# A new order for the ramp of an attention and feed-forward kernel: statistics, q, k, mask rows by ScalarE, and other turns for the small jobs

### What is the reference?

```python
x = x + cross_attention(layernorm(x), ctx, mask, mask)   # x: 16 x 256 x 512, 16 heads of 16
x = x + ffn(layernorm(x))                                # 512 -> 1376 -> 512
# attention, per head: q = Wq x + bq, k = Wk ctx + bk, v = Wv ctx + bv
dot  = einsum('bhdt,bhds->bhts', q, k) / sqrt(16)
mask = target_mask[:, :, :, None] * source_mask[:, :, None, :]
dot  = mask * dot - (1 - mask) * 1e6
out  = einsum('bhts,bhds->bhdt', softmax(dot) * mask, v)
# ffn: w = lut[idx] (16 entries) for gate, up and down; h = silu(x Wg) * (x Wu); h Wd
```

### What does the change do?

The ramp gets a new order: VectorE does the table's picks and weights, then the statistics, then the masks; q is projected before k and stacked first; k's second half comes straight after. The mask rows are loaded from ScalarE's queue and copied in two parts; their stores to memory go from SyncE's queue to GpSimd's. The diagonals are made by ScalarE, and the second half of v is projected in turn 3. Steps 8 to 24 are spread over turns 0 to 12. The DMAs of the maxima, but for the first, are sent by ScalarE. The second batch's q, k and v halves move from turns 4, 7 and 9 to 9, 11 and 13. A look runs in every turn from 2 to 62, five turns having two. Fewer zero matmuls run at the start (26 for 32), and four more run behind the first k stack.

```diff
-FIRST_GROUPS = 6
+FIRST_GROUPS = 4
...
-WARM = 32
+WARM, KEEP = 26, 4
...
-LEAD = 11
+LEAD = 12
...
-FIRST_STEPS = ((8,), (9,), (10, 11), (12, 13), (14, 15))
-NEXT_JOBS = {4: "v", 7: "q", 9: "k", 19: "v", 23: "q", 25: "k"}
-MAX_TURNS = (5, 13, 21, 29)
-
-LOOK_TURN = [1 + n * (B * TURNS - 3) // (LOOKS - 1) for n in range(LOOKS)]
+FIRST_STEPS = ((8,), (9,), (10,), (11, 12), (13, 14), (15,), (16,), (17,), (18, 19), (20,), (21,), (22,), (23, 24))
+EARLY = 6
+V_LATE = 3
+NEXT_JOBS = {9: "q", 11: "k", 13: "v", 19: "v", 23: "q", 25: "k"}
+MAX_TURNS = ((6, 13, 20, 28), (4, 12, 20))
+
+TWICE = (46, 50, 54, 58, 60)
+LOOK_TURN = sorted(TWICE + tuple(range(2, 63)))
...
     steps = [("step", 0, n) for n in range(QTURNS)]
-    stacks = [(name, 0, s) for s in range(2) for name in ("ks", "qs")]
-    return [("mask", 0, 0), ("k", 0, 0), ("q", 0, 0)] + stacks[0:2] + steps + [("max", 0, 0)] + stacks[2:4]
+    return ([("q", 0, 0), ("k", 0, 0), ("qs", 0, 0), ("ks", 0, 0)] + steps
+            + [("ks", 0, 1), ("max", 0, 0), ("qs", 0, 1), ("mask", 0, 0)])
...
-    if m in MAX_TURNS and not (last and m == MAX_TURNS[-1]):
-        s = MAX_TURNS.index(m) + 1
+    if m in MAX_TURNS[b]:
+        s = MAX_TURNS[b].index(m) + 1
         made.append(("max", b + s // 4, s % 4))
+    if b == 0 and m == V_LATE:
+        made.append(("v", 0, 1))
     if m in NEXT_JOBS and not last:
         made.append((NEXT_JOBS[m], b + 1, m // (TURNS // 2)))
     return made
...
+HELD = [("k", 0, 1), ("v", 0, 0), ("q", 0, 1)]
 RING = FIRST + [e for b in range(B) for m in range(TURNS) for e in entries_of(b, m)]
 PLACE = {e: i for i, e in enumerate(RING)}
...
 
-    return LOOK_TURN[2 * k - 3] + 1 + t if k > 1 else t
+    return (LOOK_TURN[2 * k - 3] + 1 + t) if k > 1 else 1 + k + k * t
 
...
         if e in HELD:
-            return (ps_t[:, 0, :], ps_t[:, 1, :], ps_j[:], ps_o[:])[HELD.index(e)]
+            return (ps_t[:, 0, :], ps_j[:], ps_t[:, 1, :])[HELD.index(e)]
         at = 2 * (PLACE[e] % RINGS)
...
 
+    def load_weight(eng, name, half):
+
+        w_sb, of = {"q": (wq_sb, wq), "k": (wk_sb, wk)}[name]
+        cols = slice(half * P, (half + 1) * P)
+        eng.dma_start(w_sb[:, :, cols], of[:, cols].rearrange("(p k) o -> p k o", p=P)
+                      ).then_inc(weight_in[(name, half)], 16)
+
+    def max_rows(eng, n):
+
+        half, g2 = n % 4 // 2, n % 2
+        drained(eng, ("max", n // 4, n % 4))
+        for part in range(2):
+            eng.dma_start(qs[MAXROW + 4 * part:P:64, half, 2 * g2:2 * g2 + 2, :],
+                          mt[:, g2, part, :]).then_inc(max_in if n else max0_in, 16)
+
     with nc.Block() as block:
 
...
             def load_context(b, par):
+                sp.dma_start(mb[:, par, :], mask[bass.ds(b, 1), 0, :].to_broadcast([P, T])).then_inc(mb_in, 16)
                 sp.dma_start(cm[:], ctx[bass.ds(b, 1), :, :].rearrange("o (p t) f -> p (o t) f", p=P)
                              ).then_inc(ctx_in, 16)
-                sp.dma_start(mb[:, par, :], mask[bass.ds(b, 1), 0, :].to_broadcast([P, T])).then_inc(mb_in, 16)
 
             def stack(b, s, readers):
...
                 half, g2 = ((s - 1) % 4) // 2, (s - 1) % 2
+                if 4 * b + s == 1:
...
 
-            def max_rows(n, half, g2):
-
-                drained(sp, ("max", n // 4, n % 4))
-                for part in range(2):
-                    sp.dma_start(qs[MAXROW + 4 * part:P:64, half, 2 * g2:2 * g2 + 2, :],
-                                 mt[:, g2, part, :]).then_inc(max_in, 16)
-
             load_rows(0)
+            load_weight(sp, "q", 0)
             load_context(0, 0)
-            sp.wait_ge(mparts_rdy, 1)
-            sp.wait_ge(blank_out, 16)
-            for b in range(B):
-                sp.dma_start(mask_rows[b, 1, :, :].rearrange("(h j) t -> h j t", j=D)[:, 14:16, :],
-                             mz[4:6, :].unsqueeze(1).to_broadcast([2, 2, T])).then_inc(mrow_out, 16)
-            for side in range(2):
-                for j in range(MASKS):
-                    at = 32 * (2 * side + (QMASK, KMASK)[side][j])
-                    sp.dma_start(mask_rows[:, side, j:2 * D:D, :],
-                                 mz[at:at + B, :].unsqueeze(1).to_broadcast([B, 2, T])).then_inc(mrow_out, 16)
             for j in range(REPS):
                 spread_words(sp, j)
-            max_rows(0, 0, 0)
-            sp.wait_ge(hold_done, 2)
+            sp.wait_ge(hold_done, len(HELD))
             load_rows(1)
+            max_rows(sp, 0)
             stack(0, 2, 0)
-            sp.wait_ge(hold_done, len(HELD))
-            load_context(1, 1)
 
             def load_group(n):
...
                 for turn in range(TURNS):
-                    if turn == 2 * (1 - b):
+                    if turn == 0:
                         stack(b, 3, b * TURNS)
+                    if turn == V_LATE + 1 and not last:
+                        filled(sp, ("v", 0, 1))
+                        load_context(1, 1)
                     if turn in (2, 10, 18, 26):
                         gather(b, turn // QTURNS)
-                    if turn in (6, 14, 22):
-                        s = turn // QTURNS + 1
-                        max_rows(b * 4 + s, s // 2, s % 2)
-                    if turn == 12 and not last:
+                    if turn == 14 and not last:
                         stack(b + 1, 0, b * TURNS + QTURNS)
                     if turn == 17 and not last:
...
                         stack(b + 1, 2, b * TURNS + 3 * QTURNS)
-                    if turn == 30 and not last:
-                        max_rows(b * 4 + 4, 0, 0)
...
             pool.memset(zero[:, 0, :], 0.0).then_inc(blank_rdy, 1)
-            pool.wait_ge(ones_set, 1)
-            for b in range(B):
-                pool.dma_start(num[b:P:32, 0, :], mask[b, :, :].to_broadcast([4, T])).then_inc(mask_in, 16)
             pool.memset(ident[:], 0.0).then_inc(ident_rdy, 1)
...
             pool.dma_start(mask_rows.rearrange("b s j t -> (b s j) t"), zero[:, 0, :]).then_inc(blank_out, 16)
-            for k in range(5):
+            for k in range(IDXS):
+                load_indices(k)
+            pool.wait_ge(mparts_rdy, 1)
+            pool.wait_ge(mlow_rdy, 1)
+            pool.wait_ge(blank_out, 16)
+            for b in range(B):
+                pool.dma_start(mask_rows[b, 1, :, :].rearrange("(h j) t -> h j t", j=D)[:, 14:16, :],
+                               mz[4:6, :].unsqueeze(1).to_broadcast([2, 2, T])).then_inc(mrow_out, 16)
+            for side in range(2):
+                for j in range(MASKS):
+                    at = 32 * side + 64 * (QMASK, KMASK)[side][j]
+                    pool.dma_start(mask_rows[:, side, j:2 * D:D, :],
+                                   mz[at:at + B, :].unsqueeze(1).to_broadcast([B, 2, T])).then_inc(mrow_out, 16)
+            for k in range(IDXS, FIRST_GROUPS):
                 load_indices(k)
             pool.wait_ge(mrow_out, 16 * (2 * MASKS + B))
             for s in (2, 3):
                 spread_mask(pool, 0, s)
-            for k in range(5, FIRST_GROUPS + IDXS):
+            for k in range(FIRST_GROUPS, FIRST_GROUPS + IDXS):
                 load_indices(k)
             mask_values(0, 0, 0)
-            mask_values(0, 0, 1)
...
-                    if turn == 5 and not last:
+                    if turn == 7 and not last:
                         inv_std(b + 1)
+                    if b == 0 and turn == V_LATE + 1:
+                        mask_values(0, 0, 1)
...
                 rows = rows_of(*e)
+                if e in HELD:
+                    act.wait_ge(hi_out, 2)
...
+                for part in range(2):
+                    for t in range(LQ):
+                        ins = act.activation(diag[:, part, t, :], eye[:], ACT.Copy, scale=lutw[:, part, t:t + 1])
+                ins.then_inc(diag_rdy, 1)
 
             def take_stack(e):
 
@@ -702,16 +725,17 @@
                 act.activation({"ks": ks, "qs": qs}[name][:, s // 2, 2 * (s % 2):2 * (s % 2) + 2, :].bitcast(F32R),
                                place_of(e), ACT.Copy).then_inc(ring_act, 1)
 
+            act.wait_ge(ones_set, 1)
+            for b in range(B):
+                act.dma_start(num[b:P:32, 0, :], mask[b, :, :].to_broadcast([4, T])).then_inc(mask_in, 16)
+            load_weight(act, "k", 0)
+            act.dma_start(b_sb[:], bqk).then_inc(bias_in, 16)
             act.dma_start(lut_b[:, 0, :], lut.to_broadcast([P, LUT])).then_inc(small_in, 16)
-            load_weight("q", 0)
-            load_weight("k", 0)
-            act.dma_start(b_sb[:, 0:2], bq).then_inc(bias_in, 16)
-            act.dma_start(b_sb[:, 2:4], bk).then_inc(bias_in, 16)
             act.wait_ge(half_rdy, 1)
             act.activation(lt[:, 7:8], mhalf[:, 0:1], ACT.Exp)
             act.wait_ge(rows_in, 16)
-            load_weight("k", 1)
-            load_weight("q", 1)
+            load_weight(act, "k", 1)
+            load_weight(act, "q", 1)
```

(214 more changed lines are left out.)

6 lines of the change are left out of this document (4 added, 2 removed).

### Where does the old version spend its time?

One profiled execution on the slowest core, in us unless ns is written; L12 is line 12 of the kernel. 1 busy time (PEld: TensorE's weight loads), 2 busy tenths in 40 slices (PEclk: granted clock), 3 DMA queues, 4 the chain that ended last, 5 costly groups with the idle time before them and its releaser, 6 DMA issues.

```text
span 320.9 us, 6144 instructions; the slowest of 8 cores (312.9 to 320.9 us)
## 1 busy us (share of the span) xinstructions
PE 283.2 (88%) x2454; PEld 148.4 (46%) x2454; DVE 199.7 (62%) x333; ACT 147.5 (46%) x213; POOL 70.7 (22%) x104
## 2 busy tenths in 40 slices
PE   8546977598989799996999969999989999999996
PEld 3214554152333243331333323333578865788855
DVE  1485899958786588795488965876055463344411
ACT  1006137334876565884578865887621102111100
POOL 7030404022322220655211350012313000000000
PEclk9966979989999799999599997999999999999999
DMA  5731868715289544669674754612121201000001
GB/s 131 151 103 40 290 241 240 249 32 182 81 262 292 147 135 163 232 146 301 231 225 155 227 197 169 222 44 74 39 55 33 100 0 35 33 2 0 2 9 56
DMA packets 23063, 42.74 MB, mean 133 GB/s; under 512 B 4628, under 2 KB 6876, under 8 KB 23036
## 3 DMA queue, kind: packets, MB, share of 16 engines
q1 hardware_dynamic: 16460, 27.81, 26.9%
q0 software_dynamic: 4768, 13.63, 15.1%
q10 hardware_dynamic: 1808, 0.93, 1.0%
HBM read 16.84 MB, written 2.51 MB: 60 GB/s over the span
## 4 chain that ended last, share of the span: by engine, by line
PE 65%; DVE 14%; issue 9%; DMA 5%; ACT 3%; SPq 2%; POOL 0%; DVEq 0%; ACTq 0%
PE ps_j L1128 14%; PE ps_u L1269 8%; PE ps_d L1286 8%; PE ps_g L1269 8%; PE ps_o L1196 7%; PE ps_s L1136 6%; DVE mx L867 5%; PE ps_t L1136 4%; DMA num<-mask 3%; DVE onehot L878 3%; PE ps_s L1114 2%; DMA qs<-mt 2%; PE ps_s L1150 2%; ACT probs L727 2%; PE ps_s L1109 2%
## 5 line engine op out<-in xcount | busy, mean ns | idle before, releaser
L867 DVE TENSOR_REDUCE mx<-ps_s 128x2 f32<-128x1024 f32 x64 | 77.5, 1220 | 32.0 <-PE ps_s L1136 31.9
L1128 PE MATMUL ps_j<-onehot,diag 128*32 128x512 fp8e4 (+1 forms) x1056 | 71.5, 393 | 10.4 <-DVE onehot L878 6.9
L727 ACT ACTIVATE probs<-ps_t 128x1024 f32<-128x1024 f32 x64 | 65.4, 1022 | 32.5 <-PE ps_t L1136 31.7
L878 DVE TENSOR_SCALAR onehot<-spread,bits 128x1024 uint32<-128x1024 uint32 (+1 forms) x66 | 51.2, 781 | 3.0 <-DMA spread<-words 1.7
L732 ACT ACTIVATE w<-ps_j 128x512 f16<-128x512 f32 (+1 forms) x66 | 39.0, 591 | 23.0 <-PE ps_j L1128 22.3
L1128 PEld LDWEIGHTS ps_j<-onehot,diag 128*32 128x32 f16 x1056 | 23.2, 97 | 46.8 <-ACT w L732 17.6
L562 POOL DMA_DIRECT2D idx_sb<-idx x33 | 20.2, 612 | 96.0 <-ACT words L413 95.9
L1196 PE MATMUL ps_o<-probs,vt 128*17 128x512 f32 x256 | 34.4, 612 | 0.1
L1136 PE MATMUL ps_t<-qs,ks 64*128 64x512 f32 x128 | 29.6, 458 | 4.9 <-DMA qs<-mt 2.8
L1269 PE MATMUL ps_u<-xt,w 128*128 128x256 f16 (+1 forms) x264 | 32.4, 273 | 1.0 <-DVE hf L1073 1.0
L777 ACT ACTIVATE sil<-ps_g,scales 128x256 f32<-128x256 f32 (+1 forms) x22 | 10.4, 474 | 49.3 <-PE ps_g L1269 46.1
(11 more groups left out here) (139 smaller groups left out, 227.6 us busy)
## 6 DMA issues: line engine op xcount, KB each, us to landing
spread<-words SPq DMA_DIRECT2D x64, 256.0 KB, 4.2
idx_sb<-idx POOLq DMA_DIRECT2D x32, 256.0 KB, 3.7
qs<-qp SPq DMA_DIRECT2D x12, 128.0 KB, 3.8
ks<-kp SPq DMA_DIRECT2D x12, 128.0 KB, 4.7
xn<-x SPq DMA_DIRECT2D x2, 512.0 KB, 4.9
cm<-ctx SPq DMA_DIRECT2D x2, 512.0 KB, 6.9
num<-o_sb SPq DMA_DIRECT2D x32, 32.0 KB
rows<-x POOLq DMA_DIRECT2D x4, 256.0 KB, 3.1
```

The costliest lines, as they stand in the source:

```text
L727: act.activation(probs[:, g % 2, 2 * pp:2 * pp + 2, :], ps_t[:], ACT.Exp, scale=0.25).then_inc(exp_done, 1)
L867: dve.tensor_reduce(mx[:, s % 2, col:16:8], place_of(("step", b, n)), X, ALU.max).then_inc(ring_out, 1)
L878: ins = dve.tensor_scalar(onehot[:, k % 2, t, :, 0:n], half, (3, 1)[t], bits16[:].bitcast(U32), (ALU.logical_shift_left, ALU.logical_shift ...
L1128: ins = pe.matmul(ps_j[Q * g:Q * g + Q, 0:wide], diag[:, part, e, :], ones[:, e // 2:2 * wide:2], start=e == 0, stop=e == LQ - 1)
```

### How long did it take before?

| | us |
|---|---|
| median of 3 runs | 320.11 (319.13 to 322.01) |
| profiled execution | 322.71, span of its slowest core 320.9 |
| first scores of turn 0 (TensorE) | 49.23 |
| feed-forward from about | 235 |
| TensorE matmul busy | 283.2 (88%) |
| VectorE busy | 199.7 (62%) |
| ScalarE busy | 147.5 (46%) |
| GpSimd busy | 70.7 (22%) |

### Did it help?

The edit saved 4.0% of the run time.

| | before | after |
|---|---|---|
| median | 320.47 us (4 runs) | 307.58 us (4 runs, 306.49 to 309.30) |
| ratio | | 0.9601, 95% interval 0.9538 to 0.9664 |
| profiled execution | 322.71, span 320.9 | 307.45, span 305.6 |
| first scores of turn 0, slowest core | 49.23 | 40.32 |

The kernel is 4.0% faster, 12.9 us by the medians; 310.5 us had been forecast. In some executions the cores of one die, or of both, take several per cent longer at a lower clock; the ratios in this document leave those executions out.

A forecast was written before the change was run, and what follows sets the result against it. Bounds: the ramp, one serial chain up to turn 0, then 64 turns with TensorE busy roughly nine tenths of the time. 320.1 - 10.5 + 2 - 2 = 309.6, with 1 us allowed for new waits: 310.5 us, range 306 to 315.5.

The forecast's parts named there:

- The ramp's chain: Ramp up to the first stack: statistics start near 9 to 10 us instead of 16.17, first stack at 18 to 18.5, 7.5 us less.
- Between the first step and turn 0: End of the ramp: k's second half fills a gap, second v projection leaves for turn 3; 3 us less, turn 0 about 38.5 us.
- That the turns would be neutral: The 64 turns behind the ramp: added v projection and shorter waits were to cancel, plus 2 and minus 2 us.
- plus 2 for the moved v projection, minus 2 for shorter waits: In the turns: TensorE gets back 1.95 us of v projection; spread steps and maxima sent from ScalarE save about 2 us.
- 1 us for new waits in the early turns: Early turns: an allowance of 1 us for new waits, taking the sum of 309.6 to 310.5 us.
- the single 2.8 us of the maxima's DMA: In the turns: TensorE waited 2.8 us once for maxima; sending their transfer from ScalarE may save part of it.
- The feared loss: ScalarE's seven maxima sends each delay exponentials 1.5 us and the clock falls before q: about 322 us; slower by over 1%: 0.02.
- The other half of the fear: Ramp, new gap before q: the clock falls again; with the ScalarE delays the gain would be gone, about 322 us.

### Why was the prediction right, and which of its steps were wrong?

**The outcome.** 310.5 us was forecast (306 to 315.5 us), and 307.58 us measured, 0.9601 of the time before (0.9538 to 0.9664). Direction and range held, but the sum was put together wrongly: it took all of the gain from the ramp, 10.5 us, and none from the turns. Of the gain that was measured, 4.4 us were there at turn 4 and 7.6 us came behind it (medians of the cores). That the total came within 3 us is luck: two errors of opposite sign nearly cancel.

**The main cause.** Two parts that add up, an earlier first turn and turns that stall TensorE less. Turn 0 came 8.3 us earlier; 3.9 us of that went in turns 0 to 3, which took 13.8 us instead of 9.9 us, and from turn 4 on the new turns saved 7.6 us. Two runs that took one part each agree. With the new turns and the statistics started as late as before, turn 4 came 3.9 us later than in the kernel before and the end 3.6 us earlier: 7.5 us saved from turn 4 on. With the new ramp and the old turns, 2.5 us were gained at turn 4 and 3.9 us at the end. In ratios, the new ramp with the old turns took 0.9916 of the time before, the new turns with late statistics 0.9805, and both together 0.9601. The two single gains, 0.8% and 2.0%, are less than the 4.0% of both, because each of the two kernels pays for the longer turns 0 to 3 (14.8 and 13.7 us), which the whole change pays only once.

**The ramp's chain: right in kind, too large in size.** The statistics were forecast at 9 to 10 us and began at 4.93 us, since x had landed; but the mask rows were only there at 10.87 us, and VectorE waited 4.06 us for them ahead of normalising, a wait that the forecast did not have. The first stack came at 20.26 us, not at 18 to 18.5 us, on the slowest core also since q still ran at the lower clock (3.62 us), after 3.51 us without work. Between the first step and turn 0, 3 us less were forecast and 1.7 us came (15.8 instead of 17.5 us). Turn 0 was forecast 10.5 us earlier, which is 38.7 us, though 38.5 us was written; it came 8.9 us earlier, at 40.32 us, having waited 2.58 us for the first maxima's DMA. That a delay there costs what it lasts was right in the new turns: with the statistics put back, turn 0 came 8.5 us later and the median span was 8.4 us longer.

**That the turns would be neutral: wrong.** The step that failed was "plus 2 for the moved v projection, minus 2 for shorter waits", with 1 us for new waits in the early turns. It missed two things of opposite sign. First, half of the ramp's gain was gone by turn 4 (8.3 us at turn 0, 4.4 us at turn 4, medians of the cores), where the moved v projection, VectorE's q and k cuts, first one-hot words and a lower clock meet; their shares were not separated. Secondly, the new turns make up for more than that. Turns 16 to 31 alone took 42.9 instead of 50.9 us. With only the old schedule of the looks put back they took 49.1 us, and the kernel 1.5% more; with only the maxima's DMAs put back on SyncE's queue, turns 28 to 31 took 2.1 us more. The looks lose their time in a chain, seen at turn 16: of two looks ahead of the value products, the second waits for ScalarE's copy, the next step is late, VectorE makes the next one-hot words behind that step's maxima, and TensorE waits 1.84 us for them. The turns with two looks, their place in the turn and the place of the one-hot words were put back together; the new kernel has five turns with two looks without this chain, so two looks in a turn are not enough to cause it. These waits were in the profile before, as 6.9 us of TensorE's wait for one-hot words in total with single waits of up to 1.8 us, and the prediction passed them by for the single 2.8 us of the maxima's DMA. Part of the gain seen up to turn 48 is only work moved: four looks now run later, and turns 48 to 61 take 35.1 instead of 29.1 us.

**Between steps, projections and maxima.** With the new ramp and all turns old the ratio is 0.9916, with only the looks old 0.9747. The 1.7% between them belongs to the spread of the early steps, the moved projections, the second v half and the maxima together. They were not tried one by one, but for the queue of the maxima: with SyncE as the sender the ratio was 0.9645, 0.4% more than with ScalarE and within the intervals. The wait that this sender brings back ahead of turn 32 shows in turns 28 to 31, with 12.1 us against 10.0 us.

**The feared loss: half of it came.** ScalarE's in-order sends were to hold up the exponentials by 1.5 us seven times. The kernel with those sends moved back to SyncE was no faster. The other half of the fear, a fall of the clock in the gap ahead of q, came on three of eight cores: q took 3.16 to 3.62 us on them and 1.95 or 1.96 us on the others. The slowest core is one of the three, and they were the three last to reach turn 0, at 38.78 to 40.32 us against 36.44 to 38.30 us.

**The clock.** Filling both idle stretches of the new ramp with zero matmuls took the median time at the lower of the two levels (1.2 GHz) from 10.2 to 3.4 us and left the ratio at 0.9602. The Trainium skill, "TensorE: Matmul & The Clock Gate", Terms, puts the penalty at about the throttled time times (1 - K/N), K/N being the share of clock pulses let through; by that rule, an estimate, half of 6.8 us, some 3.4 us, would have come back. The measurement decides: at turn 12 the filled kernel was 1.0 us ahead, and at the end it was not ahead at all. In turns 0 to 3 part of the faster work only made TensorE wait longer, for exponentials and maxima. The 1.0 us then went in turns 12 and 13, where behind a wait of 2.0 us for maxima the clock fell on five of eight cores with the fill and on two of eight without it. On these cores turns 12 to 15 took 15.5 us, on those at full clock 13.9 to 14.0 us: 1.5 us for some 3.4 us at the lower level, close to what the rule gives, where TensorE's work is what the turns hang on. In the kernel before, a like fill took q from 3.75 to 1.96 us and left turn 0 where it was.

### What carries over to other kernels?

A ramp that is cut short only pays if the pipeline behind it can take the earlier start: price the first turns again, with the moved work in them, before adding the gain to the end. When a group of small jobs is spread evenly by rounding, look for the turns that get two, and at what stands between the two: ahead of the value products, the second look of turn 16 set off waits on two engines; with the value products between them, and the one-hot words made at another place, two looks in turn 46 did not. Two experiments that take half of a change each can share a cost; compare them turn by turn before calling their gains dependent on each other. In the list of waits, take the group with the largest total first, and trace one of its longest members to the engine that began it.

### What did the runs show of the hardware that was not expected?

- The two mask loads that went first into ScalarE's queue held VectorE until 10.87 us, though they carry 8 KB each, while 512 KB of x had landed before 4.93 us. From GpSimd's queue, before, they held it until 12.43 us. The cause was not tried; from 8 to 12 us the DMA engines were busy for 0.86 of the time.
- The first maxima's DMA took 3.90 us from its issue (36.28 to 40.18 us in the chain of waits), behind the issues of eight 256 KB transfers of index words and of the second batch's x, with 331 GB/s over the stretch of 30 to 40 us. Whether they are what delays it was not tried.
- After one and the same wait of 1.97 us the clock fell on some cores and not on others: in the kernel after on two of eight, in turns 12 and 13, with 1.5 us lost on these two.
- A removed stretch of lower clock can come back elsewhere: the fill took 6.8 us of it away by the medians, but three more cores fell to the lower clock in turns 12 and 13, and its slowest core spent 17.1 us at the lower clock.
